# The transposes of the last pair made one section ahead, and the output products of the fifth and sixth pair moved a section ahead

## The chip, the core and the metric

The kernel runs on one core of a Trainium2 chip. The core's engines are TensorE (PE), VectorE (DVE), ScalarE (ACT), GpSimd (POOL) and SyncE (SP), each with an instruction stream of its own; they meet at semaphores. The metric is the device time of one execution in microseconds. The kernel before was timed three times: median 251.45 us (251.18 to 252.07).

## The reference, cut to what matters

Sixteen graphs, each of 512 nodes with 64 features, pass through four layers. Each layer adds its result to its input and then normalises every node over its features.

```python
x = layernorm(x + (adj @ x) / clip(rowsum(adj), 1))            # MEAN
x = layernorm(x + (adj @ x) @ W1.T)                            # LINEAR
x = layernorm(x + sum_k (T_k(L) @ x) @ W2[k] + b2)             # CHEB, k = 0..3
#   L = I - d adj d,  d = rowsum(adj) ** -0.5,  T_k = 2 L T_(k-1) - T_(k-2)
x = layernorm(x + adj @ (x @ W3) + b3)                         # CONV
```

Everything is float32. `adj` is 16 matrices of 512x512 (16.8 MB), each used in six products.

## The kernel before, in words

**Pairs.** The graphs are taken two at a time, eight pairs 0 to 7. A pair fills the 128 rows of a tile with two graphs of 64 features. One product is a step `(stage, pair)` with the stages MEAN, LINEAR, CHEB0, CHEB1, CHEB2 and CONV: 16 matmuls of 512 columns in a bank `pt`. ScalarE copies `pt` to SBUF (L705). Then a fold, 32 small matmuls (128 for CHEB2, which weighs four powers), turns the result back to rows and applies the layer's weights in `two_banks`.

**Behind a fold.** For MEAN, LINEAR and CONV VectorE adds the residual (`add_mean` L822 to L842, `add_residual` L849), ScalarE squares the sum (L725), VectorE sums the squares (L855), GpSimd raises them to the power -0.5 (L1042), and VectorE multiplies by it (`normalise`, L876). For CHEB2 the squares are taken from the fold's bank, L859 and L862 sum them, L869 normalises, and GpSimd adds the bias of the last layer to the result (`add_bias`, L1056). MEAN products read `centred`; LINEAR and CONV products read `xf`; the powers CHEB0 to CHEB2 read `z`.

**Turns.** A product needs the pair's matrices with rows and columns exchanged, in `at`. A pair has eight jobs; jobs 0 to 27 are transposed on TensorE, jobs 28 to 63 on VectorE in one instruction each (`turn`, L814). Jobs 56 to 63 belong to pair 7: 56 to 59 read graph 14, 60 to 63 graph 15. The product of MEAN waits for them by `at_by_dve`, at each of its four column blocks.

**The order.** All of it is written out by hand. `SECTIONS` holds 21 entries; each has the products that TensorE issues, then the folds (`uses`), then how folds share banks. VectorE's loop over the same table issues for a section: the residuals of all its folds, the sums of squares of all, the first turn, the normalisations in the order of the folds, and the other turns. GpSimd's loop takes the powers of all the section's folds and then the biases. `JOBS_IN` says how many turns each section holds. The last section is written out apart: there VectorE normalises around the halves of the last step, `LAST = (CONV, 7)`, which runs in two halves of 256 columns (L668, L742, L962, L967, L972, L1098) so that its chain is shorter. ScalarE's loop copies a section's products and then squares its folds, in that order.

**Output.** SyncE stores each pair when it is normalised: pairs 4 and 5 in eight transfers of 32 KB each (L463), the others in two. Its last two transfers (L413) are the halves of graph 14; ScalarE's queue stores pair 6 and graph 15.

Of the kernel before, what the change touches and what calls it, by code (L numbers as in the profile page):

```python
# [18 lines left out]
MEAN, LINEAR, CHEB0, CHEB1, CHEB2, CONV = range(6)  # L19
# [25 lines left out]
     [((CHEB0, 6), (CHEB0, 7)), (("x", 6), ("x", 7)), ((CHEB1, 4),)]),  # L45
    ([(CHEB1, 5), (CHEB2, 4)], [(CHEB1, 5), (CHEB2, 4)], [((CHEB1, 5),), ((CHEB2, 4),)]),
    ([(CHEB1, 6), (CHEB2, 5)], [(CHEB1, 6), (CHEB2, 5)], [((CHEB1, 6),), ((CHEB2, 5),)]),
    ([(CHEB1, 7), (CHEB2, 6)], [(CHEB1, 7), (CHEB2, 6)], [((CHEB1, 7),), ((CHEB2, 6),)]),
    ([(CONV, 4), (CHEB2, 7)], [(CONV, 4), (CHEB2, 7)], [((CONV, 4),), ((CHEB2, 7),)]),
    ([(CONV, 5), (CONV, 6)], [(CONV, 5), (CONV, 6)], [((CONV, 5), (CONV, 6))]),  # L50
]
LAST = (CONV, 7)
PRODUCTS = FIRST + [step for products, _, _ in SECTIONS for step in products] + [LAST]
# [2 lines left out]
def folds_of(uses):  # L56

    return [use for use in uses if use[0] != "x"]
# [14 lines left out]
EARLY = 28  # L73
FIRST_LATER = 32
IN_HALVES = 48
JOBS_IN = [0, 1, 3, 5, 8, 5, 2, 2, 2, 2, 2] + [0] * 10
JOBS = [list(range(FIRST_LATER + sum(JOBS_IN[:k]), FIRST_LATER + sum(JOBS_IN[:k + 1]))) for k in range(len(SECTIONS))]
CENTRE_IN = {4: 4, 5: 5, 6: 6, 7: 7}

# [11 lines left out]
def resnorm_kernel(nc, x, adj, w1, w2, b2, w3, b3, out):  # L91
# [24 lines left out]
    with ctx:  # L116
# [104 lines left out]
        def product_count(s, q):  # L221
            return PRODUCTS.index((s, q)) + 1

        def norm_count(s, q):
            return NORM_STEPS.index((s, q)) + 1
# [13 lines left out]
        def y_of(s, q):  # L239
            return y[Y_STEPS.index((s, q)) % Y_BUFS]  # L240
# [131 lines left out]
        def by_row(t, q, width=feat):  # L372
            return cols_of(t, q).unsqueeze(2).broadcast_to([P, rows, width])

        def by_graph(t, q, width=feat):
            return cols_of(t, q).rearrange("p (g t) -> p g t", g=2).unsqueeze(3).broadcast_to([P, 2, tiles, width])

        def graphs_of(t):
            return t[:, :, :].rearrange("p (g t) f -> p g t f", g=2)

        def graphs_in(use):


            if use in SINGLES:
                return bank_of(use)[:, :].rearrange("p (t g f) -> p g t f", g=2, f=feat)
            return banks_of(use).rearrange("p g (t f) -> p g t f", f=feat)
# [5 lines left out]
        def parts_of(q):  # L392

            return sum(groups if in_blocks(q, g) else 1 for g in range(2))
# [381 lines left out]
        def _(dve):  # L776
# [39 lines left out]
            def add_mean(q):  # L816


                own = graphs_in((MEAN, q))
                wait_filled(dve, (MEAN, q))  # L820
                sums = own[:, :, :, feat - 1]
                nc.vector.tensor_scalar(cols_of(inv_deg, q).rearrange("p (g t) -> p g t", g=2), sums, 1.0, None,  # L822
                                        ALU.max).then_inc(clip_done, 1)
                nc.vector.tensor_copy(cols_of(rowsum, q).rearrange("p (g t) -> p g t", g=2), sums)\
                    .then_inc(rows_summed, 1)
                dve.wait_ge(clip_done, q + 1)
                nc.vector.reciprocal(cols_of(inv_deg, q), cols_of(inv_deg, q)).then_inc(stats_done, 1)
                wait_y_read(dve, MEAN, q)
                dve.wait_ge(stats_done, q + 1)
                to = y_of(MEAN, q)  # L830
                mine = others(to)
                nc.vector.tensor_tensor(graphs_of(to)[:, :, :, 0:feat - 1],
                                        own[:, :, :, 0:feat - 1],
                                        by_graph(inv_deg, q, feat - 1), ALU.mult).then_inc(part_done, 1)
                dve.wait_ge(part_done, q + 1)
                nc.vector.tensor_tensor(mine, mine, others(centred[q % SLOTS]), ALU.add)\
                    .then_inc(residual_added, 1)
                dve.wait_ge(residual_added, q + 1)
                nc.vector.tensor_reduce(to[:, :, feat - 1:feat], mine, AX.X, ALU.add, negate=True)\  # L839
                    .then_inc(y_done, 1)  # L840
                dve.wait_ge(rows_summed, q + 1)
                nc.vector.reciprocal(cols_of(inv_sum, q), cols_of(rowsum, q))  # L842

            def add_residual(s, q):
                wait_filled(dve, (s, q))
                wait_y_read(dve, s, q)
                if s == CONV:
                    dve.wait_ge(biased_done, CHEB2_STEPS.index((CHEB2, q)) + 1)
                nc.vector.tensor_tensor(graphs_of(y_of(s, q)), graphs_in((s, q)), graphs_of(residual_of[s][q % SLOTS]),  # L849
                                        ALU.add).then_inc(y_done, 1)  # L850

            def sum_squares(s, q):
                dve.wait_ge(squared, norm_count(s, q))
                if s != CHEB2:
                    nc.vector.tensor_reduce(cols_of(var_eps, q), square_of(s, q)[:, :, :], AX.X, ALU.add)\  # L855
                        .then_inc(variance_done, 1)
                    return

                nc.vector.tensor_reduce(cols_of(var_eps, q), square_of(s, q)[:, :, 0:feat], AX.X, ALU.add)\  # L859
                    .then_inc(spread_done, 1)  # L860
                dve.wait_ge(spread_done, CHEB2_STEPS.index((s, q)) + 1)
                nc.vector.scalar_tensor_tensor(cols_of(var_eps, q), cols_of(rowsum, q), EPS, cols_of(var_eps, q),  # L862
                                               ALU.mult, ALU.add).then_inc(variance_done, 1)

            def normalise(s, q):
                k = q % SLOTS
                dve.wait_ge(rstd_done, norm_count(s, q))
                if s == CHEB2:
                    nc.vector.tensor_tensor(graphs_of(xf[k]), graphs_in((s, q)), by_graph(rstd, q), ALU.mult)\  # L869
                        .then_inc(norm_done, 1)  # L870
                    return
                if s == MEAN and q >= SLOTS:

                    dve.wait_ge(product_done, product_count(CONV, k))
                    dve.wait_ge(biased_done, CHEB2_STEPS.index((CHEB2, k)) + 1)
                nc.vector.tensor_tensor((z if s == CONV else xf)[k][:, :, :], y_of(s, q)[:, :, :], by_row(rstd, q),  # L876
                                        ALU.mult).then_inc(norm_done, 1)
                if s == LINEAR:
                    dve.wait_ge(norm_done, norm_count(s, q))
                    dve.wait_ge(d_done, q + 1)  # L880
                    if q >= SLOTS:
                        dve.wait_ge(stored[k], 16 * parts_of(k))
                    nc.vector.tensor_tensor(z[k][:, :, :], xf[k][:, :, :], by_row(d, q), ALU.mult)\
                        .then_inc(scaled_done, 1)

            def next_power(s, q):
                wait_filled(dve, (s, q))
                nc.vector.tensor_tensor(graphs_of(z[q % SLOTS]), graphs_in((s, q)), by_graph(inv_sum, q), ALU.mult)\  # L888
                    .then_inc(power_done, 1)
# [86 lines left out]
            for n, (_, uses, _) in enumerate(SECTIONS):  # L976
                jobs = JOBS[n]
                norms = [step for step in folds_of(uses) if step[0] in NORMS]
                for step in folds_of(uses):
                    if step[0] in (CHEB0, CHEB1):  # L980
                        next_power(*step)
                    elif step[0] == MEAN:
                        add_mean(step[1])
                    elif step[0] != CHEB2:
                        add_residual(*step)
                for step in norms:
                    sum_squares(*step)
                if n == len(SECTIONS) - 1:

                    normalise(*norms[0])  # L990
                    for h in range(2):
                        last_residual(*LAST, h)
                    last_variance(*LAST, 0)
                    normalise(*norms[1])
                    continue

                for job in jobs[:1]:
                    turn(job)
                for step in norms:
                    normalise(*step)  # L1000
                if n == 2:
                    set_up_weights()
                for job in jobs[1:]:
                    turn(job)
                if n in CENTRE_IN:
                    sum_feat(CENTRE_IN[n])
                    centre(CENTRE_IN[n])
# [135 lines left out]
```

## Time and profile before

| | us |
|---|---|
| median of three executions | 251.45 |
| the profiled execution | 251.53 |
| its span, first to last instruction | 249.7 |
| TensorE matmul busy | 233.9 (94%) |
| VectorE busy | 133.9 (54%) |
| ScalarE busy | 64.5 (26%) |
| GpSimd busy | 97.2 (39%) |
| mean granted TensorE clock | 0.967 |

The chain of work that ended last runs through TensorE for 87% of the span, through VectorE and GpSimd for 3% each. An instruction's line in a row is its line in the kernel; `x16` means that 16 of a kind are merged, and what stands in brackets is the idle time ahead of it and what ended that.

### The profile page before, as it was taken

The page shows a single profiled execution, that of the slowest core. Times are in us where ns is not written, and L with a number is a line of the kernel's source. Part 1 is how long each engine was busy: PE and PEld are TensorE (multiplying, and loading weights), DVE is VectorE, ACT ScalarE, POOL GpSimd, SP SyncE. Part 2 cuts the span into 40 slices and gives each one's busy share as a digit, 9 for nine tenths or more (in the row PEclk, how much of TensorE's full clock was granted, in tenths as well). Part 3 has the DMA queues.
Part 4 walks back from the last instruction along what each step waited for, and adds up shares of the span by engine and source line. Part 5 has one row for each costly group of instructions (what it writes and reads, how often), then busy time and mean ns, then how long its engine had stood idle before and what let it go on. Part 6 is the DMA issues. An engine that isn't in the chain of part 4 may idle for free.

```text
span 249.7 us, 7673 instructions
## 1 busy us (share of the span) xinstructions
PE 233.9 (94%) x3391; PEld 112.2 (45%) x3391; DVE 133.9 (54%) x256; ACT 64.5 (26%) x112; POOL 97.2 (39%) x99
## 2 busy tenths in 40 slices
PE   7899999999999999999997499999999999999970
PEld 7675554434535355265332024443535536535340
DVE  0476896787852667657667607677503122224172
ACT  2443532223312122031221103312312211112140
POOL 1205235694660013452654801797300042244353
PEclk9999999999999999999999569999999999999995
DMA  7999838970093777961000000110000000000104
GB/s 237 393 358 354 170 60 167 209 141 3 3 189 82 165 171 167 176 77 47 0 1 3 21 21 3 45 34 11 3 0 3 5 0 3 5 0 3 45 8 122
DMA packets 40225, 21.86 MB, mean 88 GB/s; under 512 B 19936, under 2 KB 38400, under 8 KB 40192
## 3 DMA queue, kind: packets, MB, share of 16 engines
q1 hardware_dynamic: 39296, 20.95, 34.5%
q8 instruction: 27, 0.44, 0.8%
q10 hardware_dynamic: 832, 0.39, 0.6%
q14 instruction: 6, 0.05, 0.1%
q0 software_dynamic: 64, 0.03, 0.0%
HBM read 19.27 MB, written 2.10 MB: 86 GB/s over the span
## 4 chain that ended last, share of the span: by engine, by line
PE 87%; DVE 3%; POOL 3%; DMA 2%; ACT 2%; issue 1%; SPq 1%; POOLq 0%; DVEq 0%; ACTq 0%
PE pt L567 66%; PE two_banks L607 13%; PE two_banks L522 4%; DMA a_rows<-in_adj_dram 2%; POOL rstd L1042 2%; PE two_banks L596 2%; PE two_banks L534 1%; ACT pt_sb L705 1%; PE two_banks L578 1%; DVE var_eps L855 1%; POOL rstd L1098 1%; ACT square L725 1%; POOLq L116 0%; SPq L455 0%; SPq L443 0%
## 5 line engine op out<-in xcount | busy, mean ns | idle before, releaser
L1042 POOL TENSOR_TENSOR rstd<-var_eps,minus_half 128x8 f32<-128x8 f32 x31 | 50.5, 1641 | 128.1 <-DVE var_eps L855 69.7
L567 PE MATMUL pt<-at,z 128*64 128x512 f32 x384 | 85.1, 595 | 0.0
L567 PE MATMUL pt<-at,xf 128*64 128x512 f32 x240 | 56.1, 612 | 0.4 <-issue 0.4
L567 PEld LDWEIGHTS pt<-at,z 128*64 128x64 f32 x384 | 26.8, 137 | 49.7 <-issue 48.8
L705 ACT ACTIVATE pt_sb<-pt 128x512 f32<-128x512 f32 x31 | 18.5, 596 | 81.7 <-PE pt L567 81.7
L567 PE MATMUL pt<-at,centred 128*64 128x512 f32 x128 | 31.4, 628 | 5.0 <-DVE at L814 5.0
L567 PEld LDWEIGHTS pt<-at,xf 128*64 128x64 f32 x240 | 17.1, 141 | 33.9 <-issue 33.3
L888 DVE TENSOR_TENSOR z<-two_banks,inv_sum 128x512 f32<-128x512 f32 x16 | 10.5, 685 | 32.4 <-PE two_banks L607 32.1
L814 DVE STREAM_TRANSPOSE at<-a_rows 128x512 f32<-128x512 f32 x36 | 23.5, 689 | 4.0 <-DMA a_rows<-in_adj_dram 4.0
L725 ACT ACTIVATE square<-y 128x512 f32<-128x512 f32 x23 | 14.4, 633 | 28.0 <-DVE y L839 14.4
L705 ACT ACTIVATE power_t<-pt 128x512 f32<-128x512 f32 x16 | 9.6, 597 | 40.8 <-PE pt L567 40.8
L876 DVE TENSOR_TENSOR xf<-y,rstd 128x512 f32<-128x512 f32 x16 | 14.2, 889 | 10.5 <-POOL rstd L1042 10.5
L567 PEld LDWEIGHTS pt<-at,centred 128*64 128x64 f32 x128 | 8.8, 141 | 21.2 <-issue 12.3
L855 DVE TENSOR_REDUCE var_eps<-square 128x8 f32<-128x520 f32 x23 | 15.4, 689 | 4.4 <-ACT square L725 4.1
L1025 POOL TENSOR_TENSOR d<-rowsum,minus_half 128x8 f32<-128x8 f32 x8 | 13.5, 1691 | 0.0
L699 ACT ACTIVATE at<-two_banks 128x512 f32<-128x512 f32 x20 | 10.7, 602 | 10.0 <-PE two_banks L534 5.6
L607 PEld LDWEIGHTS two_banks<-ident,power_t 64*64 64x64 f32 x512 | 8.8, 134 | 8.1 <-issue 8.1
L1056 POOL TENSOR_TENSOR z<-xf,b_sb 128x512 f32<-128x512 f32 x8 | 10.2, 1273 | 5.6 <-DVE xf L869 5.6
L607 PEld LDWEIGHTS two_banks<-w_sb,pt_sb 64*64 64x64 f32 x512 | 8.9, 134 | 7.0 <-issue 6.4
L1049 POOL TENSOR_TENSOR centred<-xf,inv_d 128x504 f32<-128x504 f32 x8 | 10.3, 1282 | 2.7 <-DVE xf L876 2.7
L522 PEld LDWEIGHTS two_banks<-ident,a_rows 128*128 128x128 f32 x80 | 10.1, 208 | 2.4 <-issue 2.4
L607 PE MATMUL two_banks<-w_sb,pt_sb 64*64 64x64 f32 x512 | 10.7, 223 | 0.4 <-ACT pt_sb L742 0.2
(84 smaller groups left out, 202.1 us busy)
## 6 DMA issues: line engine op xcount, KB each, us to landing
a_rows<-in_adj_dram SPq DMA_DIRECT2D x5, 1024.0 KB, 8.4
a_rows<-in_adj_dram SPq DMA_DIRECT2D x20, 256.0 KB, 7.0
a_rows<-in_adj_dram SPq DMA_DIRECT2D x32, 128.0 KB, 3.4
a_rows<-in_adj_dram SPq DMA_DIRECT2D x4, 512.0 KB, 4.9
centred<-in_x_dram SPq DMA_DIRECT2D x11, 128.0 KB, 4.3
out_dram<-z SPq DMA_DIRECT2D x7, 128.0 KB, 1.9
centred<-in_x_dram SPq DMA_DIRECT2D x20, 32.0 KB, 3.2
out_dram<-z SPq DMA_DIRECT2D x20, 32.0 KB, 1.8
```

The costliest lines, as they stand in the source:

```text
L522: last = nc.tensor.transpose(bank_of(use)[:, t * P:(t + 1) * P], a_rows[b % A_BUFS][:, t, block_of(c)], ident[:, :])
L567: last = nc.tensor.matmul(pt[n % 2][g * feat:(g + 1) * feat, :], source[:, g * tiles + c, :], at[q % AT_SLOTS][:, g, c, :], start=(c == 0) ...
L607: last = nc.tensor.matmul(banks_of(use)[h * feat:(h + 1) * feat, g, t * feat:(t + 1) * feat], rows_t[graph_rows(g), n:n + feat], weight(gr ...
L699: nc.scalar.activation(at[q % AT_SLOTS][:, g, c, :], bank_of(use)[:, :], ACT.Copy)\
L705: nc.scalar.activation(rows_t_of(s, q)[:, :], pt_of(s, q)[:, :], ACT.Copy).then_inc(pt_copied, 1)
L725: nc.scalar.activation(square_of(s, q)[:, :, 0:feat].rearrange("p (g t) f -> p g t f", g=2), own, ACT.Square, scale=feat ** -0.5).then_inc ...
L814: nc.vector.transpose(to, blocks[..., first:first + 2 * group - 1:2]).then_inc(at_by_dve, 1)
L855: nc.vector.tensor_reduce(cols_of(var_eps, q), square_of(s, q)[:, :, :], AX.X, ALU.add)\
L876: nc.vector.tensor_tensor((z if s == CONV else xf)[k][:, :, :], y_of(s, q)[:, :, :], by_row(rstd, q), ALU.mult).then_inc(norm_done, 1)
L888: nc.vector.tensor_tensor(graphs_of(z[q % SLOTS]), graphs_in((s, q)), by_graph(inv_sum, q), ALU.mult)\
L1025: nc.gpsimd.tensor_tensor(cols_of(d, q), cols_of(rowsum, q), minus_half[:, :], ALU.pow)\
L1042: nc.gpsimd.tensor_tensor(cols_of(rstd, q), cols_of(var_eps, q), minus_half[:, :], ALU.pow)\
```

## The change

Two parts. The eight turns of pair 7 stood two each in sections 7 to 10 (counted from 0); now sections 7 and 8 hold three each and section 9 two. And the products of CONV for pairs 4 and 5 stand one section earlier. The fold of pair 5 moves from the last section to the one ahead of it, that of pair 4 stays. The last section, which is written out by hand on VectorE, has one normalisation instead of two. The number of instructions of every kind is the same.

```diff
-    ([(CHEB1, 7), (CHEB2, 6)], [(CHEB1, 7), (CHEB2, 6)], [((CHEB1, 7),), ((CHEB2, 6),)]),
-    ([(CONV, 4), (CHEB2, 7)], [(CONV, 4), (CHEB2, 7)], [((CONV, 4),), ((CHEB2, 7),)]),
-    ([(CONV, 5), (CONV, 6)], [(CONV, 5), (CONV, 6)], [((CONV, 5), (CONV, 6))]),
+    ([(CHEB1, 7), (CONV, 4), (CHEB2, 6)], [(CHEB1, 7), (CHEB2, 6)], [((CHEB1, 7),), ((CHEB2, 6),)]),
+    ([(CONV, 5), (CHEB2, 7)], [(CONV, 4), (CHEB2, 7), (CONV, 5)], [((CONV, 4),), ((CHEB2, 7),), ((CONV, 5),)]),
+    ([(CONV, 6)], [(CONV, 6)], [((CONV, 6),)]),
...
-JOBS_IN = [0, 1, 3, 5, 8, 5, 2, 2, 2, 2, 2] + [0] * 10
+JOBS_IN = [0, 1, 3, 5, 8, 5, 2, 3, 3, 2] + [0] * 11
...
                 if n == len(SECTIONS) - 1:
 
-                    normalise(*norms[0])
                     for h in range(2):
                         last_residual(*LAST, h)
                     last_variance(*LAST, 0)
-                    normalise(*norms[1])
+                    normalise(*norms[0])
                     continue
```

VectorE in section 10, before: from its last residual to the first instruction of section 11. The two L814 are jobs 62 and 63, L876 the normalisations of MEAN 6 and CONV 1.

```order
L849 TENSOR_TENSOR y<-two_banks,z 128x512
L855 TENSOR_REDUCE var_eps<-square 128x8 x2
L814 STREAM_TRANSPOSE at<-a_rows 128x2x2x128
L876 TENSOR_TENSOR xf<-y,rstd 128x512
L876 TENSOR_TENSOR z<-y,rstd 128x512
L814 STREAM_TRANSPOSE at<-a_rows 128x2x2x128
L822 TENSOR_SCALAR inv_deg<-two_banks 128x8
```

The same place now:

```order
L849 TENSOR_TENSOR y<-two_banks,z 128x512
L855 TENSOR_REDUCE var_eps<-square 128x8 x2
L876 TENSOR_TENSOR xf<-y,rstd 128x512
L876 TENSOR_TENSOR z<-y,rstd 128x512
L822 TENSOR_SCALAR inv_deg<-two_banks 128x8
```

The two turns have left section 10; they stand in section 9, and one more turn each in sections 7 and 8.

TensorE in the last two sections and at the end, before. `pt<-at,xf` are CONV products, `pt<-at,z` that of CHEB2 7, `two_banks<-w_sb` the folds of CONV, L668 the two halves of the last product.

```order
L567 MATMUL pt<-at,xf 64x512 x8
L567 MATMUL pt<-at,z 64x512 x8
L607 MATMUL two_banks<-w_sb,pt_sb 64x64 x16
L607 MATMUL two_banks<-w_power,x_t 64x64 x16
L607 MATMUL two_banks<-w_power,power_t_3 64x64 x32
L607 MATMUL two_banks<-w_power,pt_sb 64x64 x16
L567 MATMUL pt<-at,xf 64x512 x16
L607 MATMUL two_banks<-w_sb,pt_sb 64x64 x32
L668 MATMUL pt<-at,xf 64x256 x16
```

The same place now:

```order
L567 MATMUL pt<-at,xf 64x512 x8
L567 MATMUL pt<-at,z 64x512 x8
L607 MATMUL two_banks<-w_sb,pt_sb 64x64 x16
L607 MATMUL two_banks<-w_power,x_t 64x64 x16
L607 MATMUL two_banks<-w_power,power_t_3 64x64 x32
L607 MATMUL two_banks<-w_power,pt_sb 64x64 x16
L607 MATMUL two_banks<-w_sb,pt_sb 64x64 x16
L567 MATMUL pt<-at,xf 64x512 x8
L607 MATMUL two_banks<-w_sb,pt_sb 64x64 x16
L668 MATMUL pt<-at,xf 64x256 x16
```

The first product shown is now that of CONV 5 (CONV 4 stands a section earlier), its fold comes ahead of the product of CONV 6, and the fold of CONV 6 has no other fold ahead of it.

VectorE in the last two sections, before and now, as a difference. L849 are the residuals of CONV, L855 and L859 the sums of squares of CONV and CHEB2, L869 the normalisation of CHEB2 7.

```order
-L849 TENSOR_TENSOR y<-two_banks,z 128x512
-L855 TENSOR_REDUCE var_eps<-square 128x8
-L859 TENSOR_REDUCE var_eps<-square 128x8
-L862 SCALAR_TENSOR_TENSOR var_eps<-rowsum,var_eps 128x8
-L876 TENSOR_TENSOR z<-y,rstd 128x512
-L869 TENSOR_TENSOR xf<-two_banks,rstd 128x512
 L849 TENSOR_TENSOR y<-two_banks,z 128x512 x2
-L855 TENSOR_REDUCE var_eps<-square 128x8 x2
-L876 TENSOR_TENSOR z<-y,rstd 128x512
+L855 TENSOR_REDUCE var_eps<-square 128x8
+L859 TENSOR_REDUCE var_eps<-square 128x8
+L862 SCALAR_TENSOR_TENSOR var_eps<-rowsum,var_eps 128x8
```

Both residuals of section 19, CONV 4 and CONV 5, now stand ahead of its first sum of squares, where the residual of CONV 4 alone stood.

## Rows read from the trace of the kernel before

**Rows 1.** The page, part 2: granted TensorE clock in 40 slices, in tenths.

```profile
PEclk9999999999999999999999569999999999999995
```

**Rows 2.** Waits on TensorE: who for whom, us in total, times, longest.

```profile
PE pt L567 <- DVE at L814: 5.0, 2, 3.6
```

**Rows 3.** Timeline, TensorE, 125 to 150 us: start, us, instruction, idle before.

```profile
125.78 3.65 PE L567 MATMUL pt<-at,centred 128*64 128x512 f32 x16
...
132.80 0.69 PE L607 MATMUL two_banks<-ident,pt_sb 64*64 64x64 f32 x32
...
133.89 1.94 PE L567 MATMUL pt<-at,centred 128*64 128x512 f32 x8
139.44 1.98 PE L567 MATMUL pt<-at,centred 128*64 128x512 f32 x4 [3.61 <-DVE at L814]
142.81 1.97 PE L567 MATMUL pt<-at,centred 128*64 128x512 f32 x4 [1.40 <-DVE at L814]
144.58 5.38 PE L567 MATMUL pt<-at,xf 128*64 128x512 f32 x16
149.89 0.69 PE L607 MATMUL two_banks<-ident,pt_sb 64*64 64x64 f32 x32
```

**Rows 4.** Windows: busy us of PE, PEld, DVE, ACT, POOL; clock, DMA, GB/s.

```profile
138.00:139.00 1.00, 0.00 (x0) 0.00 (x0) 1.00 (x3) 0.04 (x1) 0.82 (x1) 0.50 0.00 0
```

**Rows 5.** Timeline, VectorE, 124 to 152 us.

```profile
124.45 0.70 DVE L814 STREAM_TRANSPOSE at<-a_rows 128x512 f32<-128x512 f32 x1
125.92 0.17 DVE L822 TENSOR_SCALAR inv_deg<-two_banks 128x8 f32<-128x8 f32 x1 [0.76 <-PE two_banks L607]
...
132.36 0.70 DVE L814 STREAM_TRANSPOSE at<-a_rows 128x512 f32<-128x512 f32 x1
...
141.45 0.69 DVE L876 TENSOR_TENSOR z<-y,rstd 128x512 f32<-128x512 f32 x1 [0.91 <-POOL rstd L1042]
...
151.12 0.17 DVE L822 TENSOR_SCALAR inv_deg<-two_banks 128x8 f32<-128x8 f32 x1 [8.36 <-PE two_banks L607]
```

**Rows 6.** Windows: one microsecond after the last load of the matrices.

```profile
110.00:111.00 1.00, 1.00 (x8) 0.40 (x6) 0.96 (x4) 0.00 (x0) 1.00 (x2) 1.00 0.00 0
```

**Rows 7.** Timeline, TensorE, from 228 us to its end.

```profile
228.00 1.07 PE L567 MATMUL pt<-at,xf 128*64 128x512 f32 x3
229.50 6.65 PE L567 MATMUL pt<-at,xf 128*64 128x512 f32 x29 [0.42 <-issue]
236.08 1.45 PE L607 MATMUL two_banks<-w_sb,pt_sb 64*64 64x64 f32 x64
237.47 3.67 PE L668 MATMUL pt<-at,xf 128*64 128x256 f32 x32
241.07 0.46 PE L607 MATMUL two_banks<-w_sb,pt_sb 64*64 64x64 f32 x16
```

**Rows 8.** Timeline, VectorE and GpSimd, 226 to 246 us.

```profile
226.28 0.69 DVE L849 TENSOR_TENSOR y<-two_banks,z 128x512 f32<-128x512 f32 x1 [3.62 <-PE two_banks L607]
...
228.50 3.25 POOL L1042 TENSOR_TENSOR rstd<-var_eps,minus_half 128x8 f32<-128x8 f32 x2 [4.49 <-DVE var_eps L855]
...
231.78 0.69 DVE L869 TENSOR_TENSOR xf<-two_banks,rstd 128x512 f32<-128x512 f32 x1 [0.91 <-POOL rstd L1042]
...
242.11 0.75 DVE L962 TENSOR_TENSOR y<-two_banks,z 128x256 f32<-128x256 f32 x2
...
245.91 0.42 DVE L972 TENSOR_TENSOR z<-y,rstd 128x256 f32<-128x256 f32 x1 [0.55 <-POOL rstd L1098]
```

**Rows 9.** Timeline, the queue of SyncE, from 240 us.

```profile
242.22 4.62 SPq L463 DMA_DIRECT2D out_dram<-z  x8
246.89 1.16 SPq L413 DMA_DIRECT2D out_dram<-z  x2
```

**Rows 10.** Timeline, GpSimd and VectorE side by side, 167 us.

```profile
167.06 1.03 POOL L1049 TENSOR_TENSOR centred<-xf,inv_d 128x504 f32<-128x504 f32 x1
167.13 1.50 DVE L876 TENSOR_TENSOR xf<-y,rstd 128x512 f32<-128x512 f32 x1 [0.91 <-POOL rstd L1042]
```


## The prediction

> **What bounds the kernel now.** I read four views in this order: the waits, for whether the bounding engine is ever kept waiting; the timeline around the longest wait, for what it costs in full; the timeline of the last 20 us, engine by engine; and the queue that stores the result. TensorE bounds the kernel, and in steady work it has no gap. Its one large wait is for VectorE's turns: 5.0 us in two pieces [rows 2]. They lie in the product of MEAN 7, section 11: the product starts at 133.89, runs through the column blocks whose turns exist, waits 3.61 us for job 62 and 1.40 us more for job 63 [rows 3]. The reader should see in VectorE's order why. Job 62 stands behind section 10's sums of squares, and job 63 behind both its normalisations, the second at 141.45 [rows 5], which wait for GpSimd's powers; all these start only after section 10's fold, when TensorE is already at the product that needs the turns.
>
> The wait costs more than its length. The granted clock is in its upper level, 2.4 GHz, throughout, except in two slices of 40 [rows 1]; at 138 us, some 4 us into the stretch that is mostly wait, it stands at 0.50, which is 1.2 GHz [rows 4], and the 16 matmuls of CONV 3 take 5.38 us [rows 3], where a product takes 3.51: the two products of section 10 span 125.78 to 132.80, 7.02 us [rows 3]. The two of section 11 span 133.89 to 149.89, 16.00 us [rows 3]. The full price of the stall is 16.00 - 7.02 = 8.98 us: 5.01 of waiting and 3.97 of slow clock.
>
> **Part one, the turns.** Nothing is added or taken away; eight instructions of 0.70 us change place. Jobs 62 and 63 now stand where 60 and 61 stood, so the last one is issued at 132.36 and done at 133.06, 0.83 us before the product that reads it begins [rows 3, 5]. The wait goes whole, and with no idle stretch ahead of it I take the clock to stay up. What is late next? After section 10 VectorE is busy with the normalisation of 141.45 until 142.14. The next fold begins at 149.89 and VectorE follows 1.23 us later, at 151.12 [rows 3, 5]; moved forward, the fold begins at 140.91 and VectorE could follow at 142.14. So it comes just free, and everything behind section 11 moves forward as a block. Value: -8.98. From both sides: the least is the wait alone, -5.01, if the clock fell anyway; more than -8.98 there isn't to get in that stretch.
>
> The extra turns of sections 7 and 8 cost 0.62 us of VectorE each (a turn of 0.70 beside the pitch of instructions in a row). In section 8 the tightest place is behind the turn at 124.45: the next instruction waits for TensorE until 125.92 [rows 5], 0.77 us after the turn's end; the second turn fits in with some 0.1 us to spare. In section 7 a wait for TensorE likewise stands behind the centring. Of cost I put nothing, at most 0.1, and that on VectorE alone. Both turns of graph 14 and 15 need their matrices: the DMA engines are at 0.00 at 110 us [rows 6], when the last load has landed; the first turn of graph 15 is now issued at about 125. No queue changes order: SyncE issues the same transfers.
>
> **Part two, the end of the kernel.** I count in the old trace's times, as if part one had not moved them. CONV 5's product and fold now lie ahead of CONV 6's product. TensorE's work to there: from 228.00 [rows 7] one product, 3.51, and one fold, about 0.5 (64 fold matmuls took 133.89 - 132.80 = 1.09 [rows 3]): CONV 6 starts at 232.0 and ends at 235.5. Its fold waits for ScalarE's copy, and the fold of CONV 5, which covered most of that, is gone. Old span from the fold's place to the last product: 237.47 - 236.08 = 1.39 [rows 7], with two folds in it; it stays at about 1.35 with one. TensorE could start the last product at 236.85, 0.6 ahead of before. That already leaves out a hole of 1.06 us that the old trace has at 229 (two products in 236.08 - 228.00 = 8.08 instead of 7.02; 0.42 of it stands as idle that nothing explains [rows 7]). I take it not to come back, since no other section behind the stall has one; if it does, 1.06 us are lost.
>
> But the last product needs `xf` of CHEB2 7, and this chain is longer now. The residual of CONV 5 stands on VectorE ahead of section 19's sums of squares and waits for the fold of CONV 5, which ends at 232.0. So: residual at 232.3; first sum of squares right behind, 0.65 later, since its squares have long been there; 0.79 more to the start of GpSimd's powers, at 233.75 (old: 228.50, 2.2 us after the residual at 226.28 [rows 8]); from there 3.28 to the normalisation of CHEB2 7, as in 231.78 - 228.50 [rows 8]: 237.0 to 237.7. The last product starts at 237.75 instead of 237.47, 0.3 us later, with TensorE idle ahead of it. That is a new wait of 0.9 us, on L869.
>
> The third power ends at 233.75 + 3 x 1.62 = 238.6 (two took 3.25 [rows 8]). Then GpSimd's bias for pair 7 and VectorE's normalisation of CONV 5 start together. The nearest row is a normalisation begun 0.07 us behind a GpSimd product on `xf`: 1.50 us, against 0.69 for the one at 141.45 [rows 10, 5]. I take the 1.5: CONV 5 is done at 240.15 (at 239.35 otherwise), and the residual of CONV 6 can't start before. Its squares end at 241.5, and ScalarE's copy of the last product's first half stands behind them: 241.9, the first half-fold then, not at 241.35. The residual of that half stands at 242.45, against 242.11 before [rows 8]; without the collision at 241.8. From there to the last normalisation's end it took 245.91 + 0.42 - 242.11 = 4.22 [rows 8]: 246.7 now, with 0.1 for GpSimd, whose power of CONV 6 ends at about 244.0; or 246.0; or 246.33 as before.
>
> The Trainium skill, "SBUF — State Buffer", section "SBUF: two separate sides", says that a VectorE instruction with two SBUF inputs and a GpSimd instruction that reads SBUF exclude each other for their whole length. By that rule the 1.5 us holds here too, and the trace agrees (1.50 against 0.69); without it the sum would be 0.7 us lower.
>
> And the end of the span isn't set by that chain alone. SyncE starts the eight transfers of CONV 5 at 242.22, 0.58 us each, and its last two issue only at 246.89 [rows 9]; the second begins at about 247.47, 1.1 us after its data. Now CONV 5 is stored from 240.8, when CONV 4's eight are out, to 245.4, and the queue is free: the last transfer begins with its data, at 246.75, or at 246.1 without the collision. Gain at the end: 247.47 - 246.75 = 0.7, or 1.35.
>
> **Sum.** Profiled time 251.53, of which 1.8 lie around the span and stay: 251.53 - 8.98 - 0.7 = 241.85. The median shown is 251.45, 0.08 less. I say 241.8.
>
> **Rivals.**
> A, the end gives nothing. The hole comes back ahead of CONV 5's fold and delays the long chain: 251.5 - 9.0 + 0.35 = 242.9, up to 243.6 if it is longer inside a burst of small matmuls than inside a product. For it: GpSimd, VectorE and ScalarE now stand in one line behind section 19. Against it: one hole in the whole trace.
> B, the wait goes but the clock falls all the same, or a smaller wait takes its place: 251.5 - 5.0 - 0.7 = 245.8. For it: VectorE has no slack behind section 10 any more. Against it: the clock was up over all the gapless stretches, before and behind.
> C, slower: the turns of graph 15 meet a load that isn't there, and VectorE, which works in order, stands still in section 8 with all its work behind the turn. A delay D moves job 63 by D; the product of MEAN 7 waits D - 0.83. The old kernel waited 5.01 there. So from a delay of some 6.5 us, a load that lands later than 131 us, the new kernel loses more than the old, and at 7.5 it stands at 252.5. Against it: the DMA engines at 0.00 at 110 us [rows 6].
> D, the change doesn't do what it says, because something else holds MEAN 7 in section 11 until about 142: 251.4. For it only that the wait's releaser is inferred; against it two separate gaps that both end with a turn.
>
> **Numbers.** Forecast 0.72; A 0.18; B 0.06; C 0.02; D 0.02. The likeliest gives 241.8, with 240.9 to 242.4 as its own range (the collision and the size of the new wait). Over all cases 8 in 10 lie in 240.6 to 243.3. A measurement of this kernel tells 0.3% from no change, 0.75 us; faster by more 0.96, within it 0.02, slower 0.02.
>
> **What would show it.** Waits: no TensorE wait for L814. Timeline: MEAN 7 and CONV 3 in 7.02 us. Page: no digit under 9 in the clock between the start and the end. In the last section: a TensorE wait of about 0.9 us ahead of L668, ended by `xf` of L869; one L876 of about 1.5 us beside L1056; SyncE's two last transfers not stacked behind eight. I'm wrong if the clock falls without a wait, if the hole stays, or if more than 1 us of waiting appears between sections 11 and 18.

## The result, and the profile after

| | before | after |
|---|---|---|
| median of the first comparison, us | 251.31 (4 runs) | 243.59 (4 runs, 241.87 to 244.86) |
| ratio | | 0.9686, 95% interval 0.9626 to 0.9746 |
| the profiled execution | 251.53 | 244.86 |
| its span | 249.7 | 242.8 |
| mean granted clock | 0.967 | 0.990 |

The kernel is faster, by 3.1%. The forecast was 241.8 us with a range of 240.6 to 243.3; the median lies 0.3 us above the range. Two later groups of runs of the same kernel gave medians of 242.84 and 242.38; all 14 runs together have a median of 242.84. The forecast's direction and its large term hold, its small term does not. Medians here are over all executions, while the ratios and their intervals leave out executions over 1.5% above the fastest of their kernel.

The page's clock line of the kernel after, 40 slices, in tenths, answers [rows 1]:

```profile
PEclk9999999999999999999999999999999999999996
```

The two digits under 9 in the middle are gone. The waits on TensorE after, where [rows 2] stood at the top (who for whom: us in total, times, longest):

```profile
PE two_banks L534 <- DMA a_rows<-in_adj_dram: 2.6, 1, 2.6
...
PE two_banks L607 <- issue: 0.7, 1, 0.7
PE two_banks L607 <- ACT pt_sb L742: 0.6, 1, 0.6
PE pt L668 <- DVE xf L869: 0.5, 1, 0.5
```

No wait for L814 is left. New are a wait of 2.6 us for the load of graph 1 at the very start (0.8 before), one of 0.7 us ahead of the fold of CONV 6, whose copy on ScalarE nothing covers now, and 0.5 us ahead of the last product, for `xf` of CHEB2 7.

The chain of the kernel after, in order of time (start, us, what), at the first load, in section 11 and in section 18:

```profile
3.13 8.28 DMA a_rows<-in_adj_dram
...
12.69 3.65 PE pt L567 x16
...
136.07 7.02 PE pt L567 x32
143.09 1.09 PE two_banks L607 x64
...
202.19 10.87 PE pt L567 x48
```

The products of MEAN 7 and CONV 3 run from 136.07 to 143.09, 7.02 us where 16.00 stood [rows 3]. But the first product of all starts at 12.69, and this execution carries these 2.11 us to its end: in the kernel before it started at 10.58.

VectorE, GpSimd and TensorE in the last sections (timeline), to be laid beside [rows 8]:

```profile
225.59 0.69 DVE L849 TENSOR_TENSOR y<-two_banks,z 128x512 f32<-128x512 f32 x1 [1.64 <-PE two_banks L607]
...
226.19 0.69 DVE L855 TENSOR_REDUCE var_eps<-square 128x8 f32<-128x520 f32 x1
...
226.96 4.85 POOL L1041 TENSOR_TENSOR rstd<-var_eps,minus_half 128x8 f32<-128x8 f32 x3 [5.97 <-DVE var_eps L855]
...
230.25 0.69 DVE L869 TENSOR_TENSOR xf<-two_banks,rstd 128x512 f32<-128x512 f32 x1 [0.91 <-POOL rstd L1041]
...
231.09 3.67 PE L668 MATMUL pt<-at,xf 128*64 128x256 f32 x32 [0.54 <-DVE xf L869]
231.78 1.27 POOL L1055 TENSOR_TENSOR z<-xf,b_sb 128x512 f32<-128x512 f32 x1
231.85 1.75 DVE L876 TENSOR_TENSOR z<-y,rstd 128x512 f32<-128x512 f32 x1 [0.91 <-POOL rstd L1041]
233.52 0.68 DVE L849 TENSOR_TENSOR y<-two_banks,z 128x512 f32<-128x512 f32 x1
...
235.34 0.74 PE L607 MATMUL two_banks<-w_sb,pt_sb 64*64 64x64 f32 x32 [0.58 <-ACT pt_sb L742]
...
235.86 0.76 DVE L962 TENSOR_TENSOR y<-two_banks,z 128x256 f32<-128x256 f32 x2 [0.21 <-PE two_banks L607]
...
239.71 0.42 DVE L972 TENSOR_TENSOR z<-y,rstd 128x256 f32<-128x256 f32 x1 [0.90 <-POOL rstd L1097]
```

The reader sees the two queues of which the prediction spoke. The residual of CONV 5 (225.59) stands ahead of the first sum of squares (226.19), so GpSimd's three powers start at 226.96, `xf` of CHEB2 7 follows at 230.25 and the last product at 231.09. And the normalisation of CONV 5 takes 1.75 us beside GpSimd's bias; the residual of CONV 6 waits until 233.52, and TensorE waits 0.58 us for ScalarE's copy ahead of the first half-fold.

Laid over the old trace from section 18 on (it starts at 209.06 before, at 202.19 after), the parts are small ones. From there to L668 it takes 28.90 us instead of 28.41, from L668 to the end of the span 11.67 instead of 12.26. Together 40.57 instead of 40.67: the new end gives 0.1 us.

### The profile page after: what moved, and what is told of

Read it like the earlier page. It is cut to its first block, busy times and chain, and to the rows that moved or that the text cites. A ratio compares the mean times of both kernels' runs of the same rounds, so it can differ in the third digit from the quotient of the medians.

```text
span 242.8 us, 7673 instructions
## 1 busy us (share of the span) xinstructions
PE 229.9 (95%) x3391; PEld 112.3 (46%) x3391; DVE 134.9 (56%) x256; ACT 64.2 (26%) x112; POOL 97.0 (40%) x99
## 4 chain that ended last, share of the span: by engine, by line
PE 87%; DMA 3%; POOL 3%; DVE 1%; issue 1%; ACT 1%; SPq 1%; POOLq 1%; ACTq 0%
PE pt L567 67%; PE two_banks L607 14%; PE two_banks L522 4%; DMA a_rows<-in_adj_dram 3%; POOL rstd L1041 3%; PE two_banks L596 2%; ACT pt_sb L705 1%; PE two_banks L578 1%; DVE y L849 1%; DVE var_eps L855 1%; SPq L443 1%; PE two_banks L534 1%; POOLq L116 1%; POOL rstd L1097 0%; SPq L455 0%
## 5 line engine op out<-in xcount | busy, mean ns | idle before, releaser
L567 PE MATMUL pt<-at,z 128*64 128x512 f32 x384 | 86.1, 595 | 0.0
L567 PE MATMUL pt<-at,xf 128*64 128x512 f32 x240 | 54.3, 595 | 0.0
L567 PE MATMUL pt<-at,centred 128*64 128x512 f32 x128 | 29.2, 598 | 0.0
L814 DVE STREAM_TRANSPOSE at<-a_rows 128x512 f32<-128x512 f32 x36 | 23.2, 686 | 4.4 <-DMA a_rows<-in_adj_dram 4.3
L876 DVE TENSOR_TENSOR xf<-y,rstd 128x512 f32<-128x512 f32 x16 | 14.2, 890 | 11.2 <-POOL rstd L1041 11.2
L855 DVE TENSOR_REDUCE var_eps<-square 128x8 f32<-128x520 f32 x23 | 15.5, 689 | 4.2 <-ACT square L725 3.9
L869 DVE TENSOR_TENSOR xf<-two_banks,rstd 128x512 f32<-128x512 f32 x8 | 5.5, 692 | 10.3 <-POOL rstd L1041 10.3
```

Of the source, the lines that this page charges most:

```text
L567: last = nc.tensor.matmul(pt[n % 2][g * feat:(g + 1) * feat, :], source[:, g * tiles + c, :], at[q % AT_SLOTS][:, g, c, :], start=(c == 0) ...
L814: nc.vector.transpose(to, blocks[..., first:first + 2 * group - 1:2]).then_inc(at_by_dve, 1)
```

## The experiments

The runs are E1 to E12. Each has the kernel before beside it on the same chip, and its ratio is against that.

### E1 and E2: both kernels once more

No edit. The question was whether the late start belongs to the change.

> The changed kernel once more, unaltered. Its profile showed the first product 2.11 us later than before, behind a TensorE wait of 2.6 us for the load of graph 1, and its four times spread over 3.0 us. Theory S (the start varies from run to run and has nothing to do with the change): the profile here again has MEAN 7 and CONV 3 in 7.0 us, but its first product starts anywhere between 10.5 and 13 us, and the time over many runs lies at 241.8 to 243.5. Rival T (the change itself makes the start late): the first product starts at 12.5 us or later again, and the time is 243.5 to 245.

> The kernel before once more, unaltered, for its own spread and the start of its first product. Theory S: ratio 1.000 within 0.3%, but a first product that here, too, can stand at 10.5 to 13 us; the times spread by 2 us or more. Rival T: first product at 10.6 us and a spread near 1 us.

Measured: E1 242.84 us (242.41 to 243.47, 4 runs), ratio to before 0.9666 (0.9633 to 0.9699). E2 250.97 us (249.09 to 254.85, 12 runs), ratio 0.9982 (0.9949 to 1.0015). TensorE's first product in the profile of E1, and in that of E2 (timeline):

```profile
10.46 3.65 PE L567 MATMUL pt<-at,centred 128*64 128x512 f32 x16
```

```profile
11.48 2.79 PE L567 MATMUL pt<-at,centred 128*64 128x512 f32 x12
```

The changed kernel starts at 10.46 here, the kernel before at 11.48. Over all 14 profiles of this study the first product starts between 10.1 and 11.5 us in eleven, and at 12.69 (after), 12.75 (E10) and 13.27 (E5) in three; E10 and E5 do not have the new end, and E5 not the full new turns. Theory S holds and rival T falls: the start differs from one execution to the next, by up to 3 us, and not by the change. The times fall in two groups that fit this: E9 has four at 242.2 to 242.4 and two at 245.4 and 245.8. That the upper ones are the late starts is likely and not shown, since one execution of a kernel is profiled. The first comparison met such a late start in its profiled run.

### E3 and E4: each part alone

E3 is the kernel before with the new turns, E4 the changed kernel with the old ones.

```diff
# E3, against the kernel before
-JOBS_IN = [0, 1, 3, 5, 8, 5, 2, 2, 2, 2, 2] + [0] * 10
+JOBS_IN = [0, 1, 3, 5, 8, 5, 2, 3, 3, 2] + [0] * 11
# E4, against the changed kernel
-JOBS_IN = [0, 1, 3, 5, 8, 5, 2, 3, 3, 2] + [0] * 11
+JOBS_IN = [0, 1, 3, 5, 8, 5, 2, 2, 2, 2, 2] + [0] * 10
```

> The kernel before with the new distribution of turns alone (3, 3, 2 in sections 7 to 9). The prediction's first term: MEAN 7 and CONV 3 in 7.0 us instead of 16.0, no fall of the clock, 9.0 us less than before. If the end of the changed kernel gave nothing or little, this kernel's time equals the changed one's within 0.5 us; by the prediction's second term it is 0.7 us slower than the changed kernel.

> The changed kernel with the old distribution of turns: only the end differs from before. The prediction's second term: 0.7 us less than before. From the profile of the changed kernel (last transfer 0.45 us earlier in its own count, end of the span 0.1 us earlier) the rival: no difference, between -0.3 and +0.3 us; the stall of 9.0 us in section 11 is there whole.

Measured: E3 242.54 us, ratio 0.9651 (0.9618 to 0.9685). E4 251.30 us, ratio 0.9996 (0.9975 to 1.0018). The chain of E3 in sections 11 and 12, and at the products of CONV 5 and 6:

```profile
134.01 7.02 PE pt L567 x32
...
142.12 7.02 PE pt L567 x32
...
219.28 1.00 PE pt L567 x3
...
220.44 6.67 PE pt L567 x29
```

The turns alone give the whole gain; the new end alone gives nothing that 12 runs can tell (the interval of its ratio is -0.6 to +0.5 us). The old hole behind the third matmul of CONV 5 is in E3 too (the two products end at 220.44 + 6.67 = 227.11, after 7.83 us instead of 7.02).

TensorE in section 11 of E4, where the old turns stand:

```profile
134.08 1.94 PE L567 MATMUL pt<-at,centred 128*64 128x512 f32 x8
139.63 1.08 PE L567 MATMUL pt<-at,centred 128*64 128x512 f32 x4 [3.61 <-DVE at L814]
143.00 1.97 PE L567 MATMUL pt<-at,centred 128*64 128x512 f32 x4 [2.30 <-DVE at L814]
144.76 5.03 PE L567 MATMUL pt<-at,xf 128*64 128x512 f32 x16
149.73 0.69 PE L607 MATMUL two_banks<-ident,pt_sb 64*64 64x64 f32 x32
```

The stall is here 149.73 - 134.08 = 15.65 us long, against 16.00 in the old profile, and 15.18 in that of E2: its price is 8.63 us in E4, 8.98 in the old profile and 8.16 in E2, as the clock falls sooner or later and comes back. Of these, 5.91, 5.01 and 5.21 us are waiting and 2.72, 3.97 and 2.95 slow clock.

### E5 and E12: a shorter stall

```diff
# against the kernel before
-JOBS_IN = [0, 1, 3, 5, 8, 5, 2, 2, 2, 2, 2] + [0] * 10
+JOBS_IN = [0, 1, 3, 5, 8, 5, 2, 3, 2, 2, 1] + [0] * 10
```

> The kernel before with turns 2, 3, 2, 2, 1 in sections 6 to 10, so that job 63 alone is left in section 10, ahead of its normalisations. MEAN 7 then waits once, for a turn that ends about 5.5 us after the product's start, behind 12 of its 16 matmuls: 2.9 us of waiting instead of 5.0. Theory P (the slow clock is a price of its own, paid only behind a long enough stretch of waiting): the clock stays at 1.00, the two products of section 11 take 9.9 us, and the time is 251.1 - 8.6 + 2.9 = 245.4 us. Rival Q (any wait of this size brings the clock down): the two products take 13 us or more and the time is 247.5 to 249 us.

> The kernel before with one turn left in section 10, again, since its four times spread over 4.8 us. The first profile has 2.76 us of waiting and 11.7 us for the two products of section 11, so 1.9 us of slow clock. Theory V (whether and how long the clock falls behind a wait of 2.8 us differs from one execution to the next): a profile between 9.9 and 12.5 us for the two products, and times that spread by 2 us or more again. Rival: the same fall each time, the same 11.7 us, and a spread of 1 us.

Measured: E5 247.98 us (245.48 to 250.26, 4 runs), ratio 0.9858 (0.9783 to 0.9933); E12 245.63 us (244.64 to 249.30, 4 runs), ratio 0.9788 (0.9726 to 0.9851). TensorE in section 11, E5 and then E12 (timeline):

```profile
136.88 2.79 PE L567 MATMUL pt<-at,centred 128*64 128x512 f32 x12
142.43 1.08 PE L567 MATMUL pt<-at,centred 128*64 128x512 f32 x4 [2.76 <-DVE at L814]
```

```profile
133.88 2.79 PE L567 MATMUL pt<-at,centred 128*64 128x512 f32 x12
139.43 1.08 PE L567 MATMUL pt<-at,centred 128*64 128x512 f32 x4 [2.75 <-DVE at L814]
140.34 3.60 PE L567 MATMUL pt<-at,xf 128*64 128x512 f32 x16
143.87 0.69 PE L607 MATMUL two_banks<-ident,pt_sb 64*64 64x64 f32 x32
```

Both wait 2.75 us. In E12 CONV 3 runs at full rate behind it, the two products take 143.87 - 133.88 = 9.99 us, and the granted clock is at its upper level all through section 11. In E5 the clock goes down all the same, about 1.2 us after TensorE has begun to work again at 142.43 (0.81 over the microsecond from 143), and the two products take 11.7 us; its windows (busy us of PE, PEld, DVE, ACT and POOL; clock, DMA share, GB/s):

```profile
143.00:144.00 1.00, 1.00 (x8) 0.29 (x6) 0.53 (x1) 0.44 (x1) 1.00 (x1) 0.81 0.00 0
...
145.00:146.00 1.00, 1.00 (x4) 0.25 (x3) 0.13 (x1) 0.00 (x0) 1.00 (x1) 0.50 0.00 0
```

So neither P nor Q alone: behind a wait of this length the clock falls in one execution and not in another (theory V). That the fall also explains the spread of this kernel's times, 4.8 and 4.7 us, is not shown. The profiled execution of E5 is the slowest of its four (250.26), that of E12 the fastest of its four (244.64). Of the 5.6 us between them section 11 makes 1.7; 2.7 come from E5's late start at 13.27, and 1.0 from its last sections, 40.7 against 39.7 us from section 18 on. What the turns of the change buy is 5.0 to 5.9 us of waiting; the rest is the slow clock, which came in all three profiles that have the old wait of 3.6 us.

### E6, E7 and E8: the order of VectorE at the end

E6 puts the residual of CONV 5 behind the two sums of squares that need not wait for it; E7 puts the normalisation of CONV 5 behind the residual of CONV 6; E8 does both. All against the changed kernel.

```diff
# E6
+                late = [step for step in folds_of(uses) if n == len(SECTIONS) - 2][2:]
                 for step in folds_of(uses):
+                    if step in late:
+                        continue
...
                 for step in norms:
+                    if step in late:
+                        add_residual(*step)
                     sum_squares(*step)
# E7
+                if n == len(SECTIONS) - 1:
+                    normalise(CONV, 5)
                 for step in norms:
                     sum_squares(*step)
...
                 for step in norms:
-                    normalise(*step)
+                    if step != (CONV, 5):
+                        normalise(*step)
```

> The changed kernel with the residual of CONV 5 on VectorE behind the sums of squares of CONV 4 and CHEB2 7. Theory H (the residual at the head of the line delays everything behind section 19): GpSimd's powers start about 1.4 us earlier against the fold of CONV 4, the TensorE wait ahead of the last product goes from 0.5 us to nothing, the residual of CONV 6 stands 1.3 us earlier, and the time is 0.7 to 1.0 us less than the changed kernel's 242.8. Rival (the chain of the last halves and the transfers set the end whatever stands ahead): the same time within 0.3 us.

> The changed kernel with the normalisation of CONV 5 behind the residual of CONV 6, so that it no longer stands in line beside GpSimd's bias with the residual waiting for it. Theory K (this collision delays the squares of CONV 6, behind them ScalarE's copy of the last product's first half, and so its fold): the residual of CONV 6 stands 2.5 us earlier against L668, the TensorE wait of 0.6 us for L742 goes, the L876 of 1.75 us is 0.7 to 1.2 us, and the time falls by 0.6 us. Rival: GpSimd's queue sets the end, and the time stays within 0.3 us.

> The changed kernel with both edits. If H and K both hold: 1.2 us less than the changed kernel, about 241.6; if one of them alone counts, as that one alone; if neither, 242.8.

| | median, us | runs | ratio to before | start of L668 to start of L849 of CONV 6, us |
|---|---|---|---|---|
| changed kernel, all runs | 242.84 | 14 | | 2.43 |
| E6 | 241.60 | 6 | 0.9654 (0.9602 to 0.9707) | 2.12 |
| E7 | 242.07 | 6 | 0.9659 (0.9613 to 0.9705) | -0.23 |
| E8 | 240.90 | 6 | 0.9598 (0.9548 to 0.9648) | 0.12 |

E6, TensorE, VectorE and GpSimd at the end (timeline):

```profile
223.43 5.40 POOL L1046 TENSOR_TENSOR rstd<-var_eps,minus_half 128x8 f32<-128x8 f32 x3 [4.49 <-DVE var_eps L855]
...
224.60 0.69 DVE L849 TENSOR_TENSOR y<-two_banks,z 128x512 f32<-128x512 f32 x1
...
228.43 3.67 PE L668 MATMUL pt<-at,xf 128*64 128x256 f32 x32
...
228.87 1.76 DVE L876 TENSOR_TENSOR z<-y,rstd 128x512 f32<-128x512 f32 x1 [0.93 <-POOL rstd L1046]
230.55 0.68 DVE L849 TENSOR_TENSOR y<-two_banks,z 128x512 f32<-128x512 f32 x1
```

The last product starts without a wait for L869. GpSimd's powers start as the product of CONV 6 does, 223.43 and 223.41; in the changed kernel they start 1.5 us behind it, 226.96 and 225.45. The residual of CONV 6 stands 29.99 us behind the start of section 18 instead of 31.33. Part of this, 0.42 us, is section 18, whose three products took 10.45 us here and 10.87 there. The normalisation of CONV 5 still takes 1.76 us, and the residual of CONV 6 still stands behind it.

E8, the same engines:

```profile
227.69 3.67 PE L668 MATMUL pt<-at,xf 128*64 128x256 f32 x32
227.81 0.69 DVE L849 TENSOR_TENSOR y<-two_banks,z 128x512 f32<-128x512 f32 x1 [0.64 <-PE two_banks L607]
228.04 1.27 POOL L1063 TENSOR_TENSOR z<-xf,b_sb 128x512 f32<-128x512 f32 x1
228.42 1.44 DVE L876 TENSOR_TENSOR z<-y,rstd 128x512 f32<-128x512 f32 x1
...
231.29 0.46 PE L607 MATMUL two_banks<-w_sb,pt_sb 64*64 64x64 f32 x16
```

The residual of CONV 6 starts at 227.81, ahead of the collision, and the fold of the first half no longer waits for ScalarE. From section 18's start to the end of the span E6 needs 39.36 us, E7 39.70 and E8 38.98, against 40.57. Section 18's own products, which no edit touches, took 10.45, 10.87 and 10.59 us of that, against 10.87; behind them the edits are worth 0.8, 0.9 and 1.3 us. So in the traces theories H and K both hold, and their gains overlap by some 0.4 us. The times alone show this of both together (0.9598): no unedited copy of the changed kernel ran beside E6 and E7, and their ratios, 0.9654 and 0.9659, can't be told from its 0.9666 to 0.9700.

One item of K fell: in E7 the slow normalisation did not get faster. It took 1.75 us once more, since it still meets the bias; what went is that something waits for it.

### E9, E10 and E11: three kernels side by side

Unaltered copies of the changed kernel, of E3 and of E8, on one chip.

> The changed kernel a third time, beside the kernel with the turns alone and the one with both orders. If the new end is worth nothing as it stands, it lies within 0.5 us of the kernel with the turns alone, at 242.5 to 243.3 us; if the prediction's second term holds, 0.7 us below it.

> The kernel before with the new turns alone, again: 242.5 us, 8.2 to 8.9 us below the kernel before. In its profile the two products of CONV 5 and CONV 6 keep a hole behind the third matmul, as in all profiles of the old end so far.

> The changed kernel with both edits of VectorE's order, again: 241.0 us, 1.5 to 2 us below the changed kernel and the one with the turns alone; if its first time was luck of the start, 241.8 or more.

Measured: E9 242.38 us, ratio 0.9700 (0.9642 to 0.9758); E10 242.87 us, ratio 0.9688 (0.9640 to 0.9736); E11 240.95 us (240.60 to 241.09, 5 runs), ratio 0.9600 (0.9564 to 0.9636). All runs of a kernel together: the changed kernel 242.84 (14), the turns alone 242.54 (10), both orders 240.95 (11). The changed kernel and the turns alone cannot be told apart: on one chip it was 0.30 us slower (E1 against E3), on another 0.49 faster (E9 against E10). The one with both orders beats the changed kernel by 1.4 us on one chip (E11 against E9) and by 1.9 over all runs, and the kernel before by about 10.

E10's hole did not come as expected. The two products of CONV 5 and 6 still take 7.54 us instead of 7.02, but no single gap stands behind the third matmul. And its output queue ran faster. SyncE's last transfers in E10 (timeline):

```profile
234.85 3.63 SPq L463 DMA_DIRECT2D out_dram<-z  x8
238.53 0.92 SPq L413 DMA_DIRECT2D out_dram<-z  x2
```

The eight transfers of CONV 5 take 3.63 us where they took 4.62 [rows 9], and the last two are not late. E12 has the same 3.63; E2, E3 and E5, with the same old end, have 5.24, 4.86 and 4.81.

## Why the prediction was right and where it failed

**The turns: right in mechanism.** The wait went whole; job 63 was in place before its product, though by 0.46 us and not by 0.83 (its turn starts at 134.84 in the profile after and takes 0.70, the product's first matmul starts at 136.00); VectorE came just free at the fold of section 11 (its last normalisation starts at 143.57 and the next section at 144.25, with no idle between); nothing between sections 11 and 18 began to wait. Profile against profile the two products measured 7.02 us for 16.00, the 8.98 of the forecast.

**Its size: from one execution.** The price was read from one profile, in which the slow clock cost most, 3.97 us against 2.95 and 2.72. The profiles of E2 and E4 give 8.16 and 8.63, and the medians of the turns alone 8.6 (251.12 - 242.54, E3) and 8.05 (250.92 - 242.87, E10). The clock's share should have been a range.

**The end: the step that failed.** The prediction gained 0.7 us here, 247.47 - 246.75, and 1.35 in the alternative; the change gives 0.1 by the profiles (40.57 against 40.67) and nothing by E4's times. Much of the mechanism came: TensorE waited ahead of L668 (0.54 us, not 0.9), behind the residual at the head of VectorE's line; one L876 took 1.75 us beside GpSimd's bias (1.5 was taken); SyncE's last two transfers no longer stood behind eight. What was wrong is what stands behind the last transfer. The sum moved SyncE's last transfer forward and kept the time from there to the end of the span, 249.73 - 247.47 = 2.26. But ScalarE's queue stores the other half from the same moment on, and its transfer is longer on its way. The last transfer of each queue, from issue to landing (us, last column), ScalarE's and SyncE's before:

```profile
out_dram<-z ACTq DMA_DIRECT2D x1, 64.0 KB, 2.1
...
out_dram<-z SPq DMA_DIRECT2D x1, 64.0 KB, 1.6
```

and after, SyncE's and ScalarE's:

```profile
out_dram<-z SPq DMA_DIRECT2D x1, 64.0 KB, 1.7
out_dram<-z ACTq DMA_DIRECT2D x1, 64.0 KB, 2.1
```

Before, ScalarE's was issued at 246.37 and landed at 248.5, hidden by SyncE's, issued at 247.62 and landed at 249.2. After, both queues issue their last at 240.17:

```profile
238.84 1.68 SPq L413 DMA_DIRECT2D out_dram<-z  x2
239.13 1.42 ACTq L413 DMA_DIRECT2D out_dram<-z  x2
```

ScalarE's now lands last, and the end of the span comes 242.76 - 240.15 = 2.61 us behind the data. So 0.35 of the 0.7 were never there to be had. Of the rest, 0.21 went in the start of the last product, in a profile where the three products of section 18 took 0.42 us longer than in E4 (10.87 instead of 10.45), and 0.06 in the chain behind it. Outside the span another 0.30 were lost (2.10 for 1.80), where the forecast had nothing. Time minus span is 1.75 to 1.95 us in all 75 executions with the old end that the groups of E1 to E12 hold, and 1.75 to 2.42 in the 49 with a new end, 0.1 more on average. So a part of this belongs to the new end; its cause stays open. The four terms make 0.92, and the profile lies 244.86 - 2.11 - 241.85 = 0.90 above the sum once the late start is taken out.

The queue's delay, which was the whole gain, also differs between executions. From section 18 to the end of the span the old end takes 40.5 to 40.8 us where the eight transfers take 4.6 to 5.2 (before, E2, E3, E5), and 39.5 and 39.7 where they take 3.63 (E10, E12); the hole was smaller in these two as well. The new end takes 40.1 to 40.6 (after, E1, E4, E9). It lies between the two, which fits a gain of nothing on average. Why the transfers are issued at two paces stays open.

The outcome is that of rival A, the end gives nothing, 242.9, and the median of 14 is 242.84; its mechanism, the hole ahead of CONV 5's fold, did not come there.

**The collision.** The normalisation took 1.75 us in the changed kernel and in E7, 1.76 in E6, 1.44 in E8, where the bias had begun 0.38 us before; the bias on GpSimd kept its 1.27. The Trainium skill's rule in "SBUF — State Buffer", section "SBUF: two separate sides", that the two instructions exclude each other for their whole length, agrees with this but for 0.14 us. If VectorE waited for the bias's whole rest and then took its 0.69, it would be 1.89 us in the changed kernel and 1.58 in E8, an estimate from the rows.

**The hole.** It was taken not to come back, because no other section had one. In its old place that was right: CONV 6 of the changed kernel runs in 3.65 us. But "one hole in the whole trace" misread it as chance: it stands behind the third matmul in the profiles of E2, E3 and E5 as well, so it comes with that order of instructions. In the new order a smaller one of up to 0.42 us stands in section 18 in some profiles (10.87 in the first, 10.45 in E4 and E6). In E10 and E12, which have the old order too, the two products lose 0.5 us with no such gap. What it is no run here shows.

**The range.** It took in the unknowns of the trace and not that of the measurement. The start alone moves single executions by 2 to 3 us, and the profiled one of the first four times, 244.86, has a late start; 244.06 likely has one too. So it is in part chance that the first median lies above the range: those of E1 and E9 lie inside it. What stays in all three is that they lie above 241.8, by 0.6 to 1.8 us. The profile of one execution could not show the spread, and the three runs given (251.18 to 252.07) hid it.

## What to carry to other kernels

Work that a bounding engine needs belongs ahead of the chain that starts with that engine's own last result; two turns of 0.7 us behind such a chain cost 8 to 9 us here, a third to nearly half of it clock. When an output step is moved forward, ask what it stands ahead of in each queue: a residual ahead of two sums, and a normalisation ahead of a residual, cost 1.3 us in the traces, and the two exchanges in VectorE's order gave 1.4 to 1.9 us. When a queue is freed at the end, ask which other queue's transfer then lands last. A gain of some tenths that a forecast finds in a last chain is worth an experiment of that part alone.

## What the runs showed of the hardware

The granted clock can go down some 1.2 us after the engine has gone back to work (E5), and behind the same wait of 2.75 us it can stay up (E12). The load of the first two graphs landed 2 us or more later in 3 of the 14 profiles, of three different kernels. SyncE issues these loads at the same times before and after (0.73, 1.63 and 2.62 us). What the first product waited for in the profile after was the load issued at 3.13, which landed 8.28 us later; in the profile before it was one issued at 2.62, which landed 5.42 us later. A VectorE instruction with both inputs in SBUF took 1.44 to 1.76 us beside a GpSimd instruction of 1.27, instead of 0.69. Eight transfers of 32 KB issued in a row by SyncE took 3.63 us in some executions and 4.62 to 5.24 in others. The last transfer of 64 KB landed 1.6 to 1.7 us after its issue from SyncE's queue, and 1.8 to 2.5 from ScalarE's. Both ranges are over the fourteen profiles.
